# Attention layer, float32, one core: y transposed ahead of attention, projection banks swapped, Q K V in a row

### What is the reference?

```python
xn = layer_norm(x, norm_w, norm_b)
q, k, v = xn @ q_w + q_b, xn @ k_w + k_b, xn @ v_w + v_b   # v times the mask
att = softmax(einsum('bnhl,bmhl->bnmh', q, k) + masked, axis=2)
y = einsum('bnmh,bmhl->bnhl', att, v)
scale, shift = split(silu(cond) @ emb_w + emb_b)
h = layer_norm(y, sb_norm_w, sb_norm_b) * (1 + scale) + shift
out = x + silu(h) @ out_w + out_b
```

### What was edited?

On TensorE the transpose of y goes ahead of attention, into `proj[1]`; Q now goes to `proj[0]`, K and the output projection to `proj[1]`, V to `proj[0]`. Q, K and V follow each other, and the four score transposes come after V. In the output projection the parts with `h_lo` of both token tiles come after all parts with `h_hi`. ScalarE normalizes y at the end of an iteration, and takes K, V, the first exponential, the rounding of h and the other exponentials in that order. VectorE and GpSimd keep their orders. Waits follow the banks; the first unit and the last have their banks named.

```diff
 # ScalarE, iteration(u, p); modulate_h and evacuate_k read proj[1], stage_v proj[0]
                 if is_unit(u - 2):
-                    norm_y(u - 2)
                     modulate_h(u - 2)
-                if is_unit(u - 2):
                     tanh_h(u - 2)
+                if is_unit(u + 1):
+                    evacuate_k(u + 1)
+                if is_unit(u + 1):
+                    stage_v(u + 1, 1 - p)
                 if is_unit(u):
                     exp_scores(u, 0)
-                    exp_scores(u, 1)
-                if is_unit(u + 1):
-                    evacuate_k(u + 1)
                 if is_unit(u - 2):
                     round_h(u - 2)
-                if is_unit(u + 1):
-                    stage_v(u + 1, 1 - p)
+                if is_unit(u):
+                    exp_scores(u, 1)
...
                 if is_unit(u + 2):
                     norm_x(u + 2)
+                if is_unit(u - 1):
+                    norm_y(u - 1)
 # TensorE
             def transpose_z(u):
                 pe.wait_ge(z_ready, u + 1)
-                if since(u, 4):
-                    pe.wait_ge(result_ready, u - 3)
+                if since(u, 2):
+                    pe.wait_ge(v_staged, u)
...
-                        if n == Q and g == 0 and i == 2 * C:
-                            pe.wait_ge(zT_lo_ready, u + 1)
...
-            def project_q(u):
+            def project_q(u, bank=proj[0]):
                 pe.wait_ge(zT_hi_ready, u + 1)
-                if since(u, 1):
-                    pe.wait_ge(v_staged, u)
-                project(Q, u, proj[1]).then_inc(q_done, 1)
+                pe.wait_ge(zT_lo_ready, u + 1)
+                project(Q, u, bank).then_inc(q_done, 1)
...
-            def transpose_y(u, bank=proj[0]):
-                pe.wait_ge(zT_lo_ready, min(u + 4, NU) if isinstance(u, int) else u + 4)
-                if bank is proj[0] and isinstance(u, int) and u >= LAST - 2:
+            def transpose_y(u, bank=proj[1]):
+                pe.wait_ge(yn_ready, u + 1)
+                if bank is proj[1] and since(u, 1):
                     pe.wait_ge(result_ready, u)
-                pe.wait_ge(yn_ready, u + 1)
...
                 pe.wait_ge(h_hi_ready, u + 1)
                 for t in range(NT):
                     tokens = slice(t * P, (t + 1) * P)
-                    parts = [(h, w, c) for h, w in ((h_hi, w_out_hi), (h_hi, w_out_lo), (h_lo, w_out_hi))
-                             for c in range(C)]
-                    for i, (h, w, c) in enumerate(parts):
-                        if t == 0 and i == 2 * C:
-                            pe.wait_ge(h_lo_ready, u + 1)
-                        last = nc.tensor.matmul(bank[:, t * D:(t + 1) * D], h[:, c, tokens], w[:, c, :],
-                                                start=(i == 0), stop=(i == len(parts) - 1))
+                    for w in (w_out_hi, w_out_lo):
+                        for c in range(C):
+                            nc.tensor.matmul(bank[:, t * D:(t + 1) * D], h_hi[:, c, tokens], w[:, c, :],
+                                             start=(t == 0 and c == 0 and w is w_out_hi), stop=False)
+                pe.wait_ge(h_lo_ready, u + 1)
+                for t in range(NT):
+                    tokens = slice(t * P, (t + 1) * P)
+                    for c in range(C):
+                        last = nc.tensor.matmul(bank[:, t * D:(t + 1) * D], h_lo[:, c, tokens], w_out_hi[:, c, :],
+                                                start=False, stop=(t == NT - 1 and c == C - 1))
 # TensorE, iteration(u, p)
                 if is_unit(u + 1):
                     transpose_z(u + 1)
+                if is_unit(u - 2):
+                    transpose_y(u - 2)
                 if is_unit(u - 1):
                     attend(u - 1, 1 - p, 0)
                     attend(u - 1, 1 - p, 1)
...
-                if is_unit(u - 2):
-                    transpose_y(u - 2)
                 if is_unit(u + 1):
                     project_q(u + 1)
-                if is_unit(u):
-                    transpose_scores(u, 0)
-                    transpose_scores(u, 1)
-                if is_unit(u + 1):
                     project_k(u + 1)
                 if is_unit(u + 1):
                     project_v(u + 1)
                 if is_unit(u):
+                    transpose_scores(u, 0)
+                    transpose_scores(u, 1)
                     transpose_scores(u, 2)
                     transpose_scores(u, 3)
```

More of the change, by code:

```diff
@@ L501, in evacuate_zT, with evacuate_k @@
                                      ACT.Copy).then_inc(zT_hi_ready, 1)
-            def evacuate_k(u, k_ps=proj[0]):
+            def evacuate_k(u, k_ps=proj[1]):
                 act.wait_ge(k_done, u + 1)
@@ L511, in evacuate_k, with stage_v @@
                 last.then_inc(k_ready, 1)
-            def stage_v(u, p, v_ps=proj[1]):
+            def stage_v(u, p, v_ps=proj[0]):
                 act.wait_ge(v_done, u + 1)
@@ L532, in exp_scores, with modulate_h @@
                     s_bank[b].rearrange("p (j n) -> p j n", j=J), ACT.Exp).then_inc(exp_done, 1)
-            def modulate_h(u, y_ps=proj[0]):
+            def modulate_h(u, y_ps=proj[1]):
                 act.wait_ge(yT_done, u + 1)
@@ L611, in _ @@
                 iteration(u, u % 2)
-            norm_y(LAST - 1)
             modulate_h(LAST - 1)
@@ L616, in _ @@
             norm_y(LAST)
-            modulate_h(LAST, proj[1])
+            modulate_h(LAST, proj[0])
             tanh_h(LAST)
@@ L777, in gain_and_shift, with place_q @@
                 dve.wait_ge(mod_ready, 1)
-            def place_q(u):
+            def place_q(u, q_ps=proj[0]):
                 dve.wait_ge(q_done, u + 1)
@@ L786, in place_q @@
                     last = nc.vector.scalar_tensor_tensor(
-                        out=q_blocks[:, :, h2, :], in0=proj[1][:, :].rearrange("p (x n) -> p x n", n=N),
+                        out=q_blocks[:, :, h2, :], in0=q_ps[:, :].rearrange("p (x n) -> p x n", n=N),
                         scalar=head_rows[:, h2:h2 + 1],
@@ L859, in silu_h, with add_residual @@
                     op0=ALU.add, op1=ALU.mult).then_inc(silu_ready, 1)
-            def add_residual(u, out_ps=proj[0]):
+            def add_residual(u, out_ps=proj[1]):
                 dve.wait_ge(out_done, u + 1)
@@ L868, in _ @@
             norm_x_stats(1, 1)
-            place_q(0)
+            place_q(0, first_proj[Q])
             norm_x_mean(1)
@@ L944, in _ @@
             silu_h(LAST)
-            add_residual(LAST, proj[1])
+            add_residual(LAST, proj[0])
         @block.tensor
@@ L969, in project, with project_k, project_v @@
                 return last
-            def project_q(u):
+            def project_q(u, bank=proj[0]):
                 pe.wait_ge(zT_hi_ready, u + 1)
-                if since(u, 1):
-                    pe.wait_ge(v_staged, u)
-                project(Q, u, proj[1]).then_inc(q_done, 1)
-            def project_k(u, bank=proj[0]):
+                pe.wait_ge(zT_lo_ready, u + 1)
+                project(Q, u, bank).then_inc(q_done, 1)
+            def project_k(u, bank=proj[1]):
                 if since(u, 3):
                     pe.wait_ge(h_ready, u - 2)
+                elif u == 1:
+                    pe.wait_ge(v_staged, 1)
                 project(K, u, bank).then_inc(k_done, 1)
-            def project_v(u, bank=proj[1]):
+            def project_v(u, bank=proj[0]):
                 pe.wait_ge(q_ready, u + 1)
@@ L1044, in transpose_y, with project_out @@
                 last.then_inc(yT_done, 1)
-            def project_out(u, bank=proj[0]):
-                if bank is proj[0]:
+            def project_out(u, bank=proj[1]):
+                if bank is proj[1]:
                     pe.wait_ge(k_ready, min(u + 4, NU) if isinstance(u, int) else u + 4)
@@ L1079, in _ @@
             pe.wait_ge(w_lo_ready, Q + 1)
-            project_q(0)
+            project_q(0, first_proj[Q])
             pe.wait_ge(bias_row_ready, 1)
@@ L1163, in _ @@
             transpose_y(LAST - 1)
-            transpose_y(LAST, proj[1])
+            transpose_y(LAST, proj[0])
             project_out(LAST - 1)
-            project_out(LAST, proj[1])
+            project_out(LAST, proj[0])
 _INS = ['x', 'cond_2048', 'mask_BxS_ff1', 'L0_cond_norm_w', 'L0_cond_norm_b', 'L0_cond_q_w', 'L0_cond_q_b',
```

### What does the profiler show before the change?

One profiled execution on the slowest core, in us unless ns is written; L12 is line 12 of the kernel. 1 busy time (PEld: TensorE's weight loads), 2 busy tenths in 40 slices (PEclk: granted clock), 3 DMA queues, 4 the chain that ended last, 5 costly groups with the idle time before them and its releaser, 6 DMA issues.

```text
span 482.8 us, 17882 instructions
## 1 busy us (share of the span) xinstructions
PE 447.3 (93%) x6523; PEld 411.6 (85%) x6523; DVE 400.2 (83%) x1039; ACT 324.5 (67%) x742; POOL 287.0 (59%) x335
## 2 busy tenths in 40 slices
PE   3888899999999999999999999999999999999745
PEld 1788889989899899989999899999989998999644
DVE  5789898888988888889888888899888888898731
ACT  3342766677777766778767767777777667787553
POOL 3134666667665565667655666676656666766631
PEclk9999999999999999999999999999999999999866
DMA  8624522111222222111222221112222111011101
GB/s 221 252 62 139 155 70 67 52 52 42 58 67 67 67 67 50 54 49 46 67 67 67 67 65 42 53 39 67 67 67 67 45 45 33 19 42 46 46 23 43
DMA packets 38451, 32.71 MB, mean 68 GB/s; under 512 B 3279, under 2 KB 37278, under 8 KB 38046
## 3 DMA queue, kind: packets, MB, share of 16 engines
q1 hardware_dynamic: 38422, 32.43, 24.2%
q10 hardware_dynamic: 8, 0.00, 0.0%
HBM read 15.12 MB, written 8.39 MB: 49 GB/s over the span
## 4 chain that ended last, share of the span: by engine, by line
DVE 27%; issue 21%; POOL 20%; PE 17%; DVEq 1%; POOLq 1%; ACT 1%
POOL scores L401 11%; DVE scores L799 8%; PE s_all L1006 7%; PE proj L1057 5%; POOL h_lo L409 4%; POOL x_all L415 3%; DVE score_max L809 3%; DVE h_silu L855 3%; DVE q_blocks L786 2%; DVE zT_lo L682 2%; DVE ln_stats L834 2%; POOL ln_rstd L394 2%; DVE ln_stats L628 2%; DVE y_yn L827 1%; PE av_ps L1030 1%
## 5 line engine op out<-in xcount | busy, mean ns | idle before, releaser
L401 POOL TENSOR_TENSOR scores<-scores,score_max 128x512 f32<-128x512 f32 x128 | 145.7, 1148 | 144.7 <-DVE score_max L809 144.7
L799 DVE TENSOR_TENSOR scores<-s_all,mask_bias 128x512 f32<-128x512 f32 x128 | 84.8, 684 | 39.8 <-PE s_all L1006 38.5
L541 ACT ACTIVATE h_half<-proj,shift,gain 128x64 f32<-128x64 f32 x256 | 79.1, 414 | 39.5 <-PE proj L1042 39.5
L809 DVE TENSOR_REDUCE score_max<-scores 128x8 f32<-128x512 f32 x128 | 84.5, 681 | 2.2
L1016 PE MATMUL s_all<-ident,scores 128*128 128x128 f32 x512 | 69.3, 278 | 12.3 <-DVE scores L799 10.5
L530 ACT ACTIVATE probs_T<-s_all 128x512 f32<-128x512 f32 x128 | 69.0, 594 | 9.4 <-PE s_all L1016 9.3
L1016 PEld LDWEIGHTS s_all<-ident,scores 128*128 128x128 f32 x512 | 56.8, 142 | 19.6 <-DVE scores L799 11.6
L1030 PEld LDWEIGHTS av_ps<-v_blocks,probs_T 128*64 128x64 f32 x2048 | 63.0, 139 | 5.3 <-issue 5.3
L1006 PE MATMUL s_all<-k_rows,q_blocks 32*128 32x64 f32 x2048 | 64.4, 273 | 2.3 <-DVE bias_row L721 1.2
L1030 PE MATMUL av_ps<-v_blocks,probs_T 128*64 128x34 f32 x2048 | 66.6, 226 | 0.0
L1006 PEld LDWEIGHTS s_all<-k_rows,q_blocks 32*128 32x128 f32 x2048 | 60.1, 186 | 6.6 <-issue 2.6
(11 more groups left out here) (102 smaller groups left out, 889.6 us busy)
## 6 DMA issues: line engine op xcount, KB each, us to landing
v_blocks<-v_stage SPq DMA_DIRECT2D x128, 68.0 KB, 2.1
x_all<-in_x SPq DMA_DIRECT2D x32, 256.0 KB, 3.0
out_dram<-x_all SPq DMA_DIRECT2D x32, 256.0 KB, 2.2
mask_bias<-in_mask_BxS_ff SPq DMA_DIRECT2D x3, 1280.0 KB, 6.5
w_emb<-in_L_cond_emb_w SPq DMA_DIRECT2D x1, 1024.0 KB, 8.1
probs_T<-in_L_cond_q_w SPq DMA_DIRECT2D x1, 256.0 KB, 3.0
probs_T<-in_L_cond_k_w SPq DMA_DIRECT2D x1, 256.0 KB, 3.9
probs_T<-in_L_cond_v_w SPq DMA_DIRECT2D x1, 256.0 KB, 4.2
```

The source lines that it names most:

```text
L401: pool.tensor_tensor(scores[:, b, :, :], scores[:, b, :, :], score_max[:, b, :].rearrange("p (j o) -> p j o", o=1).broadcast_to((P, J, N)) ...
L541: last = nc.scalar.activation(h_half[:, c, b, :], y_ps[:, c * UT + b * N:c * UT + (b + 1) * N], ACT.Identity, scale=gain[:, c, bass.ds(u * ...
L799: nc.vector.tensor_tensor(scores[:, b, :, :].rearrange("p (x g) m -> p x g m", g=C), s_all[:, :].rearrange("p (x b g m) -> p b x g m", x=H ...
L809: nc.vector.tensor_reduce(score_max[:, b, :], scores[:, b, :, :], AX.X, ALU.max)\
```

### What were the times without the change?

| what | before |
|---|---|
| median of three runs | 485.91 us |
| profiled execution, its own time | 484.62 us |
| its span in the trace | 482.8 us |
| TensorE matmuls busy | 447.3 us, 93% |
| VectorE busy | 400.2 us, 83% |
| ScalarE busy | 324.5 us, 67% |
| GpSimd busy | 287.0 us, 59% |
| granted TensorE clock, mean | 0.979 |
| weight loads of the score transposes: idle of that queue just before them | 19.6 us in all |

### What was expected?

It took the chain from Q's placement through V, staging, rounding and h_lo to bound each iteration: about 0.55 us longer, 16 us over some 30 iterations. 485.9 + 16 = 502 us, range 486 to 510.

### Faster or slower?

Slower: a run takes 4.1% more time than it did.

| what | before | after |
|---|---|---|
| median | 484.38 us (4 runs) | 506.78 us (4 runs, 501.51 to 509.78) |
| ratio to before, 95% interval | | 1.0407 (1.035 to 1.0464) |
| profiled execution, its own time | 484.62 us | 501.51 us |
| its span | 482.8 us | 499.7 us |
| start of the first unit's scores to that of the last unit's, 31 iterations | 18.9 to 447.7 us, 13.83 us each | 18.5 to 467.1 us, 14.47 us each |

The kernel got slower by 4%. Nearly all of it lies in the iterations: each is longer by 0.64 us in the mean, which is 19.7 us over 31, and the end gives 2.5 us back. The medians differ by more than the two profiled spans (16.9 us): the other executions of the changed kernel took 5 to 8 us more, at a lower mean granted clock (0.970 and less, against 0.986 in the profiled one); where in them the clock fell is not traced.

What follows compares the result with a forecast made beforehand.

Steps and rivals of the forecast that it cites:

- The chain: One iteration, scores to next scores: V, staging, exponential, rounding of h, h_lo, four last matmuls; claimed to end at 14.2 us.
- Q's placement: On VectorE, whose order is kept: Q placed 8.05 us after the scores began, and V may not start sooner.
- The second end: Exponentials on ScalarE, behind the rounding: end near 13.75 us, holding the scores to about 13.95 even with h_lo ready.
- The term that was mis-sized: Growth of each iteration by about 0.55 us, 16 us over some 30 iterations.
- The ends: Parts of the run outside the repeated iterations: claimed to give back little of the 16 us.
- The total: Whole kernel: 485.9 us plus 16 us, 502 us; slower by over 1% given chance 0.76.
- The waits that were to go: TensorE's short waits ahead of score transposes (19.6 us in all), K and the output projection's h_lo parts: claimed removed.
- The other side of the forecast: Rounding and staging earlier, TensorE alone sets pace, 19.6 us saved: about 466 us; faster by over 1% given 0.15.
- The h_lo parts last: End of the output projection on TensorE: four h_lo matmuls, now last, need about 0.5 us after h_lo.

### Why was the prediction right, and where its sizes were off?

The main cause of the slowdown is the order of ScalarE's work at the end of an iteration, which the new order on TensorE brings with it. With all four score transposes behind V, ScalarE first sits idle waiting for V (1.36 us in the iteration traced, 43.2 us in all, 13.2 before), and then has V's staging (the copy of V out of PSUM), the rounding of h and four exponentials in a row. Two things that TensorE needs come out of that row late: h_lo, which GpSimd forms from the rounded h, and the last exponential, which the next unit's scores wait for. That this is the cause was measured: with two score transposes put back between Q and K, and ScalarE's order with them, all the rest of the change kept, the kernel took 479.24 us against 506.78, and was faster than before (484.55). The larger part is the place of the rounding: with it alone put ahead of V's staging, 0.53 of the 0.65 us by which an iteration had grown came back.

- **The chain.** The prediction followed one chain from Q's placement over V, its staging, an exponential, the rounding and h_lo to the last matmuls of the output projection. The links came in that order, each somewhat late. Counted from the scores, in the iteration traced staging began at 10.47 us (forecast 10.15), the rounding at 11.68 (11.45), h_lo ended at 13.68 (13.55), and the next scores began at 14.39 (14.2).
- **The second end.** It said that the exponentials would hold the scores to about 13.95 us even if h_lo were early. With the rounding put ahead of V's staging the iterations lasted 13.74 and 13.93 us in turn, with the scores waiting for the last exponential, and the kernel took 490.66 us. With three quarters of the exponentials left out as well they lasted 13.54 us in the mean and the kernel took 479.86 us, though TensorE's order was that of the changed kernel.
- **The term that was mis-sized** is the growth of an iteration, put at 0.55 us: where the pattern repeats it is 0.65 (13.72 and 14.37). The miss begins at Q's placement, taken over from before as done 8.05 us after the scores; in the iteration traced it was done at 8.26, and staging began 2.16 us after V did, not 2.04. The next two links, from staging to the rounding and from there to the end of h_lo, were each 0.1 us shorter than summed, which hid part of it. Over all 31 iterations the growth is 19.7 us instead of 16.
- **The ends** were said to give little back. They gave 2.5 us: from the start of the last scores to the end it took 35.1 us before and 32.6 after.
- **The total** was put at 502 us; the profiled execution took 501.51 and the median of four 506.78. That the sum lies beside the profiled execution is partly luck: the iterations cost 3.7 us more than summed, while the ends gave 2.5 back and the sum started from 485.9 us where the profiled execution before took 484.62. The distance of the median is not in the chain: the profiled execution had a mean granted clock of 0.986, two others 0.970 with 5 us more. What such a fall costs is seen in the profile of the kernel with the rounding moved: 10.2 us at the 1.2 GHz level made one iteration 3.0 us longer than the changed kernel's.
- **The waits that were to go.** The wait of TensorE's weight queue ahead of the score transposes was said to go; it fell from 19.6 to 8.5 us. The one for h_lo was said to go too, and grew from 5.3 to 9.5. The other side of the forecast, about 466 us if TensorE alone set the pace, was too low: with both late ends taken away the kernel took 479.86 us. V still waited there for Q's placement, 9.9 us in all; TensorE's iteration came to 13.54 us and not to 13.0 (13.65 less 19.6 over 31).
- **The h_lo parts last.** The sum had only four matmuls of the output projection behind h_lo, and this is a gain inside the loss: with the old order of the output projection, which has eight there, the kernel took 513.73 us.

The Trainium skill's page "Perfetto Trace Analysis", under "Identifying the Most-Contended Engine", says to optimize the engine with the highest occupancy first, and to judge TensorE by its weight loads or its FLOPs rather than by its busy matmuls. Here weight loads were busy for 85% of the span before and VectorE for 83%, so TensorE came first, narrowly. The change cut the waits ahead of its score transposes; the time was lost behind ScalarE, busy 64% of the span after the change, and GpSimd, 57%. Occupancy alone does not show that loss in this trace; the order inside one iteration does.

### What carries over to other kernels?

Before work of the busiest engine is moved, list what each other engine takes in order behind it: an engine that is idle a third of the time can set the period if its idle time comes first and its work last. In a software pipeline keep work that is ready early (here two exponentials, whose transposes came early) between two results that an engine must wait for. When one late end is removed, work out the next one at once: with the rounding moved 0.53 us per iteration came back, and 0.30 more only when the exponentials were cut too. And look at the clock line of each profile before two spans are subtracted: one fall to the lower level cost 3.0 us in a single iteration here.

### What was not expected of the hardware?

Cutting an exponential saves less than its share of columns: four of 128x512 took 2.06 us, four of 128x128 0.78, so a quarter of the columns cost 38% of the time.
